# A decoder's scan stage: the output bias row added by GpSimd instead of by a product on TensorE

**Trace summary.** How to read it: one execution, slowest core, us unless ns; L and a number is a source line. 1 busy time by engine, 2 the same in 40 slices (tenths; PEclk the granted TensorE clock), 3 DMA queues, 4 the chain that set the end, 5 groups by cost and what they waited for, 6 DMA issues and landing times. The chain is left out here.

```text
span 1182.2 us, 24230 instructions
## 1 busy us (share of the span) xinstructions
PE 879.7 (74%) x7408; PEld 612.1 (52%) x7408; DVE 843.6 (71%) x1681; ACT 737.6 (62%) x1276; POOL 399.5 (34%) x464
## 2 busy tenths in 40 slices
PE   2884997789999776999991097976799996593008
PEld 1443676566666575788880043444467674231008
DVE  4898774466666574899992678877677776667884
ACT  2994544667777514888880068834588886277773
POOL 0000001356565247778887000000377773000000
PEclk9997898989999957999996578689899999697558
DMA  9910000111100004655531400000110100000002
GB/s 321 385 56 1 0 0 29 43 45 28 40 21 23 19 31 127 185 167 163 173 108 49 149 1 1 0 1 16 34 45 24 43 23 2 1 0 0 0 0 71
DMA packets 60304, 71.68 MB, mean 61 GB/s; under 512 B 6081, under 2 KB 39297, under 8 KB 60098
## 3 DMA queue, kind: packets, MB, share of 16 engines
q1 hardware_dynamic: 55088, 59.99, 16.7%
q0 software_dynamic: 4992, 10.36, 2.5%
q10 hardware_dynamic: 146, 0.36, 0.1%
HBM read 30.58 MB, written 30.02 MB: 51 GB/s over the span
## 5 line engine op out<-in xcount | busy, mean ns | idle before, releaser
L1038 DVE TENSOR_REDUCE attention<-psum 128x16 f32<-128x1232 f32 x64 | 92.3, 1442 | 106.0 <-PE psum L1177 106.0
L1116 ACT ACTIVATE attention<-psum 128x512 f32<-128x512 f32 x192 | 111.0, 595 | 37.5 <-PE psum L1184 36.9
L1444 POOL DMA_INDIRECT sorted_y<-experts x92 | 109.8, 1193 | 30.2 <-issue 21.6
L1184 PE MATMUL psum<-pack,attention 128*128 128x128 f32 x768 | 113.9, 285 | 7.1 <-ACT attention L1097 1.6
L1200 PE MATMUL psum<-attention 128*32 128x128 f32 x3072 | 112.7, 280 | 6.4 <-ACT attention L1116 0.2
L964 POOL MEMSET attention<- 128x1024 f32 x2 | 1.9, 954 | 331.8 <-POOLq L481 184.6
L1097 ACT ACTIVATE attention<-attention 128x1232 f32<-128x1232 f32 x64 | 78.8, 1232 | 37.8 <-DVE attention L1041 37.7
L1184 PEld LDWEIGHTS psum<-pack,attention 128*128 128x128 f32 x768 | 83.9, 143 | 30.9 <-issue 16.4
L1200 PEld LDWEIGHTS psum<-attention 128*32 128x32 f32 x3072 | 74.7, 110 | 38.1 <-ACT attention L1116 23.9
L1041 DVE TENSOR_TENSOR attention<-psum,attention 128x1232 f32<-128x1232 f32 x64 | 92.3, 1442 | 2.9
L1427 POOL DMA_INDIRECT sorted_h<-experts x64 | 68.0, 1062 | 39.3 <-DVE experts L1515 20.1
(11 more groups left out here) (340 smaller groups left out, 2331.5 us busy)
## 6 DMA issues: line engine op xcount, KB each, us to landing
sorted_h<-time_mix SPq DMA_DIRECT2D x65, 264.0 KB, 3.9
experts<-sorted_h SPq DMA_DIRECT2D x23, 264.0 KB, 3.0
experts<-in_w_moe SPq DMA_DIRECT2D x23, 260.0 KB, 2.8
experts<-in_w_moe SPq DMA_DIRECT2D x23, 256.0 KB, 3.1
attention<-attention SPq DMA_DIRECT2D x16, 154.0 KB
attention<-kv SPq DMA_DIRECT2D x16, 154.0 KB
pack<-in_pack SPq DMA_DIRECT2D x1, 2364.5 KB, 12.7
x_norm<-sorted_y SPq DMA_DIRECT2D x4, 512.0 KB, 5.4
```

What stands on the lines that cost most here:

```text
L1038: dve.tensor_reduce(by_group(mx[:, n % 2].unsqueeze(2))[:, :, :, 0], scores, AX.X, ALU.max).then_inc(d.sem, 1)
L1116: act.activation(pT[:, k], bank(4 + (NK * n + k) % 2), ACT.Copy).then_inc(af.sem, 1)
L1184: last = pe.transpose(bank(4 + (NK * n + k) % 2)[:, grp * T:(grp + 1) * T], prob[:, n % 2, grp * GS + 128 * k:grp * GS + 128 * k + 128], m ...
L1444: pool.indirect_dma_start(sorted_y, bass.IndirectOffsetOnAxis(dest[:, n, j:j + 1], 0), y_rows[:, n % YB, j, :], None).then_inc(stored[p], 16)
```

**Timings so far.**

| What | us |
|---|---|
| median of 3 runs | 1176.37 (1175.53 to 1179.09) |
| the profiled execution, its own time | 1184.0 |
| its span in the trace | 1182.2 |
| PE, DVE, ACT, POOL busy in the span | 879.7, 843.6, 737.6, 399.5 |
| scan stage, from its first softplus to its last copy of a bank | 727.8 to 774.7 |

**Reference program.**

```python
nx = _layernorm(x, ln1_g, ln1_b)
...
y = jnp.transpose(ys, (1, 0, 2))          # the scan's output, gated
x2 = x + y @ out_W + out_b                # the change acts here
h = _layernorm(x2, ln2_g, ln2_b)
ffn = jax.nn.gelu(h @ f1_W + f1_b, approximate=False) @ f2_W + f2_b
return x2 + ffn
...
x = x + _L1_attn_ref(_layernorm(x, axis=-1), ...)
```

**Change tried.** One product makes two bias rows in PSUM at the block's start, and ScalarE copies both to SBUF, spread over the partitions. GpSimd then adds the output's bias to each chunk of the normalised rows, as soon as ScalarE has made it. TensorE's bias product in the scan stage is gone, and the identity product now opens the sum and waits for GpSimd's add.

```diff
@@ -1838,7 +1838,8 @@
     state = mem.take(2, CH, T)
     yT = mem.take(2, W)
     neg_a = mem.take(2)
-    bias = mem.take(C)
+    both_biases = mem.take(2 * C)
+    out_bias, bias = both_biases[:, 0:C], both_biases[:, C:2 * C]
     n4 = Norm(nc, mem, ctx, "ssmn", mem.x, double=True, affine=("m_ln1_g", "m_ln1_b"))
     n5 = Norm(nc, mem, ctx, "ffn", mem.xl, affine=("m_ln2_g", "m_ln2_b"), taken=True)
     padded, a_made = sem("padded"), sem("a_made")
@@ -1855,6 +1856,7 @@
     ar = Steps(sem("scan_add"), "add0 add1", 1)
     so = Steps(sem("scan_stats"), "stats0 stats1", 1)
     bias_pe, bias_act = sem("bias_pe"), sem("bias_act")
+    sb = Steps(sem("scan_bias"), "bias0 bias1")
     se = Steps(sem("scan_pe"), "out0 out1", 1)
     fh = Steps(sem("ff_hidden_pe"), "h00 h01 h10 h11", 1)
     fe = Steps(sem("ff_pe"), "out0 out1", 1)
@@ -1874,6 +1876,12 @@
             pool.memset(xp[:, :, :, 0:1], 0.0).then_inc(padded, 1)
             pool.memset(xp[:, :, :, T + 1:T + 2], 0.0).then_inc(padded, 1)
             pool.memset(decay[:, :, :, 0:1], 0.0).then_inc(padded, 1)
+            pool.wait_ge(bias_act, 1)
+            with pool.Fori(0, NIT) as it:
+                for p in range(2):
+                    rows = chunk(mem.xl, it, p)
+                    pool.wait_ge(n4.kept.sem, n4.kept.done(it, f"kept{p}"))
+                    pool.tensor_tensor(rows, rows, out_bias.unsqueeze(1).broadcast_to([128, CH, C]), ALU.add).then_inc(sb.sem, 1)
 
         @block.vector
         def _(dve):
@@ -1964,7 +1972,7 @@
             n4.scalar_seed(act)
             act.activation(neg_a[:, 0:1], mem.col("a_log"), ACT.Exp).then_inc(a_made, 1)
             act.wait_ge(bias_pe, 1)
-            act.activation(bias, bank(5)[:, 0:C], ACT.Copy).then_inc(bias_act, 1)
+            act.activation(both_biases, bank(5)[:, 0:2 * C], ACT.Copy).then_inc(bias_act, 1)
             act.preload_act_table(ACT.Sigmoid)
             act.wait_ge(padded, 3)
 
@@ -2024,7 +2032,7 @@
         def _(pe):
             for s in (n4.pe, n5.pe, ie, ce, se, fh, fe):
                 pe.sem_inc(s.sem, s.credit())
-            pe.matmul(bank(5)[:, 0:C], mem.ones[0:1, :], mem.row("f2_b"), start=True, stop=True).then_inc(bias_pe, 1)
+            pe.matmul(bank(5)[:, 0:2 * C], mem.ones[0:1, :], mem.rows[0:1, C:3 * C], start=True, stop=True).then_inc(bias_pe, 1)
 
             def inputs(it, p):
                 h = chunk(mem.hT, it, p)[:, :, 1:T + 1]
@@ -2046,16 +2054,14 @@
 
             def out(it, p, final=False):
                 pe.wait_ge(ar.sem, ar.done(it - 1, f"add{p}"))
-                pe.matmul(bank(p), mem.ones[0:1, :], biases, start=True, stop=False)
-                pe.wait_ge(n4.kept.sem, n4.kept.done(it, f"kept{p}"))
-                pe.matmul(bt(bank(p)), mem.mat("ident"), chunk(mem.xl, it, p), start=False, stop=False)
+                pe.wait_ge(sb.sem, sb.done(it, f"bias{p}"))
+                pe.matmul(bt(bank(p)), mem.mat("ident"), chunk(mem.xl, it, p), start=True, stop=False)
                 pe.wait_ge(sd.sem, sd.done(it, f"y{p}"))
                 for j in range(CH):
                     last = pe.matmul(bank(p)[:, j * C:(j + 1) * C], yT[:, p, j * T:(j + 1) * T], mem.mat("out_W"),
                                      start=False, stop=(j == CH - 1))
                 last.then_inc(se.sem, 1)
 
-            biases = mem.row("m_out_b").unsqueeze(1).broadcast_to([1, CH, C])
             skewed(pe, NIT, 2, (0, out))
             pe.wait_ge(ar.sem, ar.done(NIT - 1, "add1"))
```

**Forecast.** At half clock TensorE paces about four scan-stage chunks; without the bias product VectorE does. Gains of 1.6 us in the middle and 1.5 at the end, less 0.8 for GpSimd's add, net 2.3 us: 1174.1 us, between 1170.8 and 1179.0.

**After the run.** The kernel needs nearly the same time, 0.34% more.

| | before | after |
|---|---|---|
| median, us (20 runs each) | 1178.78 (1175.44 to 1185.59) | 1183.47 (1181.20 to 1186.40) |
| span of the profiled execution | 1182.2 | 1181.6 |
| scan stage in the trace, from ScalarE's table load to the end of its last copy of a bank | 48.25 | 50.38 |
| feed-forward stage, from there to VectorE's first copy of the next block | 47.17 | 47.54 |

The change makes the kernel slower: the ratio is 1.0034, 95% interval 1.002 to 1.0047, or some 4 us. A second comparison of the same two kernels gave 1.0032 (1.0012 to 1.0052). The spans of the two traces don't show it: the profiled execution of before was a long one (1184.0 us against the median 1178.78), so stages are compared here and not spans.

What follows compares the result with a forecast made beforehand.

Steps and rivals of the forecast that it cites:

- middle chunks, no longer paced by TensorE: Scan stage's middle: about four chunks paced by TensorE gain 0.3 to 0.5 us each without the bias product, some 1.6 us.
- end of the stage, one product and not three behind VectorE's last addition: Scan stage's end: bias and identity products done earlier, only the output product behind the last y; gain 1 to 2, say 1.5 us.
- the first chunk waits for GpSimd: Scan stage's first chunk: GpSimd's add before the identity product isn't hidden, cost 0.8 us; in later chunks most hides.
- Who paces the stage: Scan stage without the bias product: TensorE needs about 3.3 to 3.6 us a chunk; VectorE, at an estimated 5.1, sets the pace.
- The gain: Scan stage: 1.6 us in the middle plus 1.5 us at the end, from taking the bias product off TensorE.
- The cost of waiting for GpSimd: Scan stage: an add of about 1.34 us between normalised rows and identity product costs 0.8 us, in the first chunk.
- GpSimd is idle in the stage: Scan stage: GpSimd has no other work, so its add was priced only as a delay of 0.8 us.
- some slowing of VectorE by the adds beside it: Adds slow VectorE somewhat; no size of its own, part of the about 6 us loss to 1180 us.
- The clock: TensorE, with less to do, enters the feed-forward stage at half clock; with VectorE's slowing about 6 us, 1180 us; slower: chance 0.13.

**Why the prediction was wrong.**

The prediction said 1174.1 us, between 1170.8 and 1179.0, with no difference beyond 0.3% as the likeliest case and a chance of 0.13 for slower. Measured were 1183.47 us and a ratio of 1.0034. The main cause is this: GpSimd's add and VectorE's instructions with two SBUF inputs (two tiles read from the memory on the chip) keep each other out, and VectorE is what paces the scan stage once the bias product is gone. With the add in place the stage took 50.4 and 50.3 us. With a fill of about the same length in its place, which reads nothing but for which TensorE waits just the same, it took 46.2 us and the kernel 1179.0 instead of 1183.9. With an add that nobody waits for, on a tile of its own and the product back on TensorE, the stage took 51.2 us, 2.8 over before. The Trainium skill, SBUF — State Buffer, section "Who interferes with whom", states that a VectorE instruction with two SBUF inputs contends with a GpSimd instruction that reads SBUF, not with one that only writes; its section "SBUF: two separate sides" adds that whichever of the two starts first gets the shared ports for its whole length. The traces agree, with 2.11 us for a scan of 1.22 that came second to an add, and 1.22 for one beside a fill.

Point by point, in us of the scan stage, which took 45.52 us with neither product nor add, 46.23 with the fill in the add's place, and 50.3 with the add:

| term | predicted | measured | how |
|---|---|---|---|
| middle chunks, no longer paced by TensorE | -1.6 | -0.9 | 45.52 less 48.3 is -2.8; less the end |
| end of the stage, one product and not three behind VectorE's last addition | -1.5 | -1.9 | 3.72 to 1.85, from there to the last copy |
| the first chunk waits for GpSimd | +0.8 | +0.7 | 46.23 less 45.52 |
| VectorE and GpSimd keep each other out | not in the sum | +4.1 | 50.3 less 46.23 |
| sum | -2.3 | +2.0 | 48.3 to 50.3 |

- Who paces the stage: right. The prediction said VectorE would take about 5.1 us a chunk without the product; with neither product nor add a chunk takes 5.07.
- The gain: right in kind and in sum (3.1 predicted, 2.8 measured), somewhat too large in the middle, where a chunk went from 5.28 to 5.07 us, by 0.2 and not by the 0.3 to 0.5 of the prediction.
- The cost of waiting for GpSimd: right, 0.7 for 0.8.
- The step that failed: "GpSimd is idle in the stage", with its add priced only as a delay between the normalised rows and the identity product. The length of an add (1.34 us predicted; 1.40 in the mean, and 1.09 where nothing held it up) was never set against the VectorE instructions that run at the same time. The "some slowing of VectorE by the adds beside it" stood only in the way to a loss, without a price of its own, and the sum had nothing for it. It was worth 4.1 us of the stage, more than the whole gain of 2.8. The rows told enough to ask: VectorE is busy 4.54 of 5 us, so nearly any moment for the add falls beside one of its instructions, and nearly all of those but the statistics read two tiles.
- The clock: TensorE staying at half clock through the scan stage and into the feed-forward stage was named as the strongest way to a loss, at about 6 us with that slowing. Through the scan stage it didn't stay there: the granted clock was 0.90 in 741 to 747 and 0.74 in 757 to 762, where it had been 0.50. Into the feed-forward stage it came a little lower than before: in the 6 us around TensorE's first products there (from 4.3 us into the stage) it was 0.50 and in the next 6 us 0.92, against 0.56 and 1.00; that stage took 47.5 and 47.8 us against 47.2 twice. But it took 47.5 and 47.7 also with neither product nor add and with the fill, and those two kernels were not slower than before. So this way is worth 0.3 to 0.6 us at most.
- The level: the forecast started from 1176.37, the median of 3 runs. Over 20 runs, these three among them, the kernel before took 1178.78. That is 2.4 us of the miss in time and no part of the miss in the ratio.
- What is open: stage and feed-forward part together show about 2.5 us, the ratio says 4 us (its interval reaches down to 2.4). Stages that the change doesn't touch differ by about 2 us between traces of the same kernel (the projections took 51.96 and 49.90 us before), so two traces of each can't show whether there is a rest, or where.

**What to carry to other kernels.**

An idle GpSimd is not free: before work that reads SBUF is moved to it, list what VectorE does in the same moments. Where those instructions read two SBUF tiles, whichever came second waited here for the other's end, VectorE for up to 1.1 us a time (the scan, 2.3 us for 1.22). Where VectorE is busy 4.5 of 5 us and TensorE 4.1, as in this stage, a product on TensorE of 2.1 us at half clock was cheaper than an add of 1.1 us beside VectorE. Putting an instruction of GpSimd that only writes in the add's place is the quick test of what costs the time, the reading beside VectorE or the wait for GpSimd: it left 0.7 us of the cost and took away 4.1.

**What the hardware showed that was not expected.**

- The exclusion is whole and goes by arrival. With the scan 0.01 us ahead of the add (0.02 in the second trace of the changed kernel) the scan kept its 1.22 us and the add showed 2.09; with an add 0.13 us ahead of the scan, in the kernel with the product back, the scan showed 2.29.
- It works both ways: adds of about 1.09 us alone (753.52) show up to 2.09 when they come second, so GpSimd's own mean of 1401 ns already holds waits for VectorE.
- A VectorE instruction with one input, four statistics of 0.86 us, ran at full length wholly inside an add.
- With the product back on TensorE and the add beside it the kernel is 11 us slower than before by its ratio, with 2.8 us of it in the scan stage; its runs spread over 13 us. In its trace another 3.4 us went in the first layer's experts, where TensorE waited 3.08 us for a load, in code that the change doesn't touch.
